# The seam between token mixing and the feed-forward stage: last layer norm, gate logits, token lists and the order of VectorE in some pairs

## The edit

Only VectorE's own tile changes sides, and the order of work. In mixing, VectorE takes the logits of tile 1 alone, behind the whole layer norm, and TensorE those of tiles 0, 2 and 3; the block no longer waits for the store of z: GpSimd does, ahead of its first gather in the second block.

```diff
-        ON_DVE = 2
+        DVE_TILE = 1
+        PE_TILES = (0, 2, 3)
@@ sync
             sp.wait_ge(x1_out, 16 * B)
-            sp.wait_ge(z_out, 16 * B)
@@ scalar
             copy_late(B - 2, 6)
-            normalise(B - 1, 0)
             seed(OUT, B - 1, 1, slice(2, TT))
             copy_late(B - 2, 7)
+            normalise(B - 1, 0)
             normalise(B - 1, 1)
             normalise(B - 1, 2)
+            copy_late(B - 1, 0)
+            copy_late(B - 1, 1)
             normalise(B - 1, 3)
-            for i in range(2 * ON_DVE, CC):
+            for i in range(2, 2 * len(PE_TILES)):
                 copy_late(B - 1, i)
@@ vector
             def gate_rows(t):
+                dve.wait_ge(ln_ready[OUT], B + 1)
                 dve.wait_ge(z_ready, TT * (B - 1) + t + 1)
...
-            for t in range(ON_DVE):
-                gate_rows(t)
+            gate_rows(DVE_TILE)
@@ tensor
-            for i in range(2 * ON_DVE, CC):
+            for i in range(4):
                 transpose_late(B - 1, i)
-            for t in range(ON_DVE, TT):
-                route_late(B - 1, t)
+            route_late(B - 1, 0)
+            transpose_late(B - 1, 4)
+            transpose_late(B - 1, 5)
+            route_late(B - 1, 1)
+            route_late(B - 1, 2)
@@ second block, gpsimd
+            pool.wait_ge(z_out, 16 * z_stores)
             nc.gpsimd.indirect_dma_start(
                 rows0[:, 0], None, z_dram,
...
             pool.wait_ge(rehearsed, 16)
-            pool.wait_ge(index_ready, 1)
+            pool.wait_ge(first_ready, 1)
```

```diff
-            then(nc.vector.tensor_scalar(need[:], t0[:, :, NT - 1], -1.0, float(CAP), ALU.mult, ALU.add))
-            then(tt(t2[:], t0[:], totals[:, 0], ALU.subtract))
-            then(tt(t3[:], t2[:], within[:, 0], ALU.add))
-            then(tt(t2[:], t1[:], totals[:, 1], ALU.subtract))
-            then(tt(t0[:], t2[:], within[:, 1], ALU.add))
+            nc.vector.tensor_scalar(need[:], ahead[:, 0, :, NT], -1.0, float(CAP), ALU.mult, ALU.add)
+            tt(t3[:], ahead[:, 0, :, 0:NT], within[:, 0], ALU.add)
+            then(tt(t0[:], ahead[:, 1, :, 0:NT], within[:, 1], ALU.add))
             need_b = need[:].unsqueeze(2).to_broadcast([P, E, NT])
-            then(tt(t1[:], t0[:], need_b, ALU.is_lt))
+            tt(t1[:], t0[:], need_b, ALU.is_lt)
+            then(tt(best_of[:], t0[:], need_b, ALU.min))
             then(tt(t2[:], t1[:], masks[:, 1], ALU.mult))
-            then(tt(wins[:], t2[:], masks[:, 0], ALU.add))
-            then(tt(t1[:], t0[:], need_b, ALU.min))
-            then(tt(t2[:], t3[:], t1[:], ALU.add))
-
-            then(nc.vector.tensor_scalar(t1[:], wins[:], float(-N), float(N), ALU.mult, ALU.add))
-            then(tt(slot_u[:, 0], t2[:], t1[:], ALU.add))
+            tt(wins[:], t2[:], masks[:, 0], ALU.add)
+            then(nc.vector.scalar_tensor_tensor(t0[:], t3[:], float(N), best_of[:], ALU.add, ALU.add))
+            then(nc.vector.scalar_tensor_tensor(slot_u[:, 0], wins[:], float(-N), t0[:], ALU.mult, ALU.add))
...
+            def first_index():
+
+                dve.wait_ge(slots_ready, 1)
+                found = bank[4][:, 0:LIMBS * ST].rearrange("p (l s) -> p l s", s=ST)
+                then(nc.vector.tensor_scalar(tok_f[:, 0], found[:, 0], float(P), None, ALU.mult))
+                then(tt(index[:, 0], tok_f[:, 0], found[:, 1], ALU.add))
+                nc.vector.engine_nop().then_inc(first_ready, 1)
...
-            one_hot(0, first_hot)
             payloads(0, first_slot_hot, first_payload)
+            for part in range(4):
+                one_hot(0, first_hot, part, 4)
+            first_index()
             read_lists(0)
```

In all pairs but the first of an expert, VectorE's order moves the one-hot parts and the last pair's first v_lo behind the second combine:

```diff
                 if more:
                     w_sums(n + 1)
-                hot_part(0)
                 next_w(0)
                 next_w(1)
-                hot_part(1)
                 next_w(2)
                 if not more:
                     split_h(e, 0)
@@
                     read_lists(p // 2)
+                combine(e, p, 1)
                 if not more:
                     split_v(e, 0)
-                combine(e, p, 1)
-                if not more:
                     split_h(e, 1)
-                hot_part(2)
+                hot_part(0)
+                hot_part(1)
                 next_w(4)
                 combine(e, p, 2)
+                hot_part(2)
                 hot_part(3)
                 next_w(5)
```

More of the change, by code:

```diff
@@ L39, in at_least, with token_mixing @@
     engine.wait_ge(semaphore, value)
-def token_mixing(nc, x, v, time_decay, time_first, w_gate, b_gate, out, z_dram, logits, ident):
+def token_mixing(nc, x, v, time_decay, time_first, w_gate, b_gate, out, z_dram, z_out, logits, ident):
     B, T, C = x.shape
@@ L90, in token_mixing @@
         shift = sb("shift", [P, 2, TT])
-        lg_sb = sb("lg_sb", [P, 2, E])
+        lg_sb = sb("lg_sb", [P, E])
         ps_dn = ps("ps_dn", [P, 2, 2, T])
@@ L100, in token_mixing @@
         x1_out = sem("x1_out")
-        z_out = sem("z_out")
         par_in = sem("par_in")
@@ L158, in token_mixing, with late_tile @@
         late_at = {}
-        late = [(B - 2, i) for i in range(CC)] + [(B - 1, i) for i in range(2 * ON_DVE, CC)]
+        late = [(B - 2, i) for i in range(CC)] + [(B - 1, i) for i in range(2 * len(PE_TILES))]
         for key in late:
             late_at[key] = sum(1 for other in late[:late.index(key) + 1] if on_dve(*other) == on_dve(*key))
[L163 to L169, removed]
+        def late_tile(b, j):
+            return PE_TILES[j] if b == B - 1 else j
         def wait_late(engine, b, i):
@@ L412, in copy_late @@
             def copy_late(b, i):
-                act.wait_ge(zt_ready, late_done(b, i))
-                at_least(act, lg_done, routed(b, i // 2) - 1)
+                act.wait_ge(zt_ready, CC * b + i + 1)
+                at_least(act, lg_done, TT * b + i // 2 - 1)
                 nc.scalar.copy(z_t[:, i // 2 % 2, 4 * (i % 2):4 * (i % 2) + 4].rearrange("p c n -> p (c n)"),
@@ L561, in gate_rows @@
             def gate_rows(t):
+                dve.wait_ge(ln_ready[OUT], B + 1)
                 dve.wait_ge(z_ready, TT * (B - 1) + t + 1)
                 for e in range(E):
-                    used = x_sb[:, (B - 3) % XB, e] if t else v_sb[:, (B - 1) % 2, e]
-                    nc.vector.scalar_tensor_tensor(used, z_buffer(B - 1)[:, t], 1.0, gate[:, e], ALU.mult, ALU.mult,
-                                                   accum_out=lg_sb[:, t, e:e + 1]).then_inc(gate_done, 1)
+                    nc.vector.scalar_tensor_tensor(v_sb[:, (B - 1) % 2, e], z_buffer(B - 1)[:, t], 1.0, gate[:, e],
+                                                   ALU.mult, ALU.mult,
+                                                   accum_out=lg_sb[:, e:e + 1]).then_inc(gate_done, 1)
             for tiles in (range(0, 2), range(2, TT)):
@@ L575, in _ @@
             dve.wait_ge(gate_in, 16)
-            for t in range(ON_DVE):
-                gate_rows(t)
+            gate_rows(DVE_TILE)
             bias = bg_sb[:].unsqueeze(2)
             n = TT * B
[L581 to L585, removed]
+            own = n - TT + DVE_TILE
+            dve.wait_ge(gate_done, E)
+            nc.vector.tensor_tensor(logits[:, :, own:own + 1], lg_sb[:].unsqueeze(2), bias, ALU.add
+                                    ).then_inc(logits_out, 1)
+            dve.wait_ge(lg_done, n - 1)
             lg = ps_lg[:, 0:n * E].rearrange("p (n e) -> p e n", e=E)
[L587 to L590, removed]
+            for lo, hi in ((0, own), (own + 1, n)):
+                nc.vector.tensor_tensor(logits[:, :, lo:hi], lg[:, :, lo:hi],
+                                        bias.to_broadcast([P, E, hi - lo]), ALU.add).then_inc(logits_out, 1)
             dve.wait_ge(logits_out, 3)
@@ L669, in transpose_late @@
             def transpose_late(b, i):
-                pe.wait_ge(z_ready, TT * b + i // 2 + 1)
-                if i == 0 or (b == B - 1 and i == 2 * ON_DVE):
+                t = late_tile(b, i // 2)
+                pe.wait_ge(z_ready, TT * b + t + 1)
+                if i == 0:
                     pe.wait_ge(dn_ready, CC * B if b == B - 1 else CC * B - 1)
@@ L675, in transpose_late @@
                     wait_late(pe, b, i - 2)
-                elif b == B - 1:
-                    wait_late(pe, B - 2, 4 + i % 4)
+                elif b == B - 1 and i < 2:
+                    wait_late(pe, B - 2, 6 + i)
+                elif b == B - 1 and i >= 4:
+                    wait_late(pe, b, i - 4)
                 for c in range(4):
@@ L680, in transpose_late, with route_late @@
                     last = nc.tensor.transpose(late_bank(b, i)[:, c * P:(c + 1) * P],
-                                               z_buffer(b)[:, i // 2, k * P:(k + 1) * P], ident[:])
+                                               z_buffer(b)[:, t, k * P:(k + 1) * P], ident[:])
                 last.then_inc(zt_ready, 1)
-            def route_late(b, t):
```

(60 more changed lines are left out.)

## The program it belongs to

```python
x = x + wkv(time_decay, time_first, layernorm(x), ctx)          # 8 x 512 x 1024
flat_x = layernorm(x).reshape(4096, 1024)                       # z in the kernel
logits = flat_x @ Wg + bg                                       # 4 experts
top_vals, top_idx = top_k(logits, 2)
probs = softmax(logits with all but the top 2 at -inf)
for i in range(4):
    sel_p, sel_idx = top_k(where(i in top_idx, probs[:, i], -inf), 1024)
    h = gelu(flat_x[sel_idx] @ W1[i])                           # 1024 x 4096
    out = out.at[sel_idx].add(h @ W2[i] * sel_p)                # 1024 x 1024
```

## The kernel as it stood

| what | us |
|---|---|
| median of 3 runs (lowest, highest) | 3019.77 (3015.45, 3021.45) |
| profiled execution, its own time | 3022.84 |
| its span | 3021.1 |
| TensorE busy in the span | 2778.9 |
| last batch of mixing: store of z, issue to landing | 8.7 |
| start of the second block | 424.8 |
| prefix scans start, first one-hot starts | 464.25, 469.85 |
| VectorE's last payload product of the first list ends | 476.41 |
| later_hot, one part of four | 1.2 |

### Its profile

The page is one execution under the profiler, slowest core; times in us unless marked ns, Lnnn a source line. Parts: engine busy times, 40 slices in busy tenths (PEclk is TensorE's granted clock), DMA queues, the critical chain, the costliest instruction groups (busy, mean ns, idle before and its releaser), DMA issues.

```text
span 3021.1 us, 35618 instructions
## 1 busy us (share of the span) xinstructions
PE 2778.9 (92%) x12828; PEld 2325.7 (77%) x12828; DVE 2260.4 (75%) x2495; ACT 1362.4 (45%) x2001; POOL 1409.4 (47%) x961
## 2 busy tenths in 40 slices
PE   3577745999999999999999999999999999999998
PEld 2577744788888888888888888888888788888886
DVE  7999877877687777676777776676777666668775
ACT  5788723344453434444544344445443344444332
POOL 5989733335572243355533443456333333346333
PEclk9666656999999999999999999999999999999999
DMA  4444332356755555466744464566454644454445
GB/s 167 168 181 171 150 119 70 132 180 226 248 186 177 176 140 171 151 220 213 248 170 169 133 188 150 202 224 243 161 188 140 164 154 153 154 202 164 150 152 113
DMA packets 251467, 518.76 MB, mean 172 GB/s; under 512 B 16544, under 2 KB 82080, under 8 KB 251168
## 3 DMA queue, kind: packets, MB, share of 16 engines
q1 hardware_dynamic: 237328, 482.42, 45.9%
q0 software_dynamic: 13968, 34.08, 5.2%
HBM read 326.66 MB, written 189.79 MB: 171 GB/s over the span
## 4 chain that ended last, share of the span: by engine, by line
PE 77%; DMA 3%; DVE 3%; POOL 2%; issue 1%; ACT 0%; SPq 0%; DVEq 0%; ACTq 0%; POOLq 0%
PE bank L1877 25%; PE bank L1879 25%; PE bank L1878 25%; PE bank L1870 1%; DMA x_ring<-x_rows 1%; DMA b_first<-in_L_ffn_W_dram 1%; POOL out_dram L1267 1%; DVE over L1496 0%; DVE counts L1538 0%; DMA raw<-in_L_ffn_W_dram 0%; DVE w_sum L1496 0%; DVE w_lo L1496 0%; DMA h_lo<-h_rows 0%; DVE hp L1496 0%; DMA raw<-z_rows,index 0%
## 5 line engine op out<-in xcount | busy, mean ns | idle before, releaser
L1877 PE MATMUL bank<-x_hi,w_hi 128*128 128x512 f32 x1792 | 701.3, 391 | 5.6 <-DVE hp L1496 4.9
L1877 PE MATMUL bank<-v_hi,h_hi 128*128 128x512 f32 x1792 | 700.7, 391 | 0.0
L1879 PE MATMUL bank<-x_hi,w_lo 128*128 128x512 f32 x1792 | 698.5, 390 | 0.0
L1878 PE MATMUL bank<-x_lo,w_hi 128*128 128x512 f32 x1792 | 698.5, 390 | 0.0
L1879 PE MATMUL bank<-v_hi,h_lo 128*128 128x512 f32 x1792 | 697.7, 389 | 0.0
L1878 PE MATMUL bank<-v_lo,h_hi 128*128 128x512 f32 x1792 | 697.3, 389 | 0.0
L1496 DVE TENSOR_TENSOR h_lo<-h_lo,h_hi 128x1024 fp32r<-128x1024 f32 x224 | 334.4, 1493 | 200.8 <-ACT h_hi L1323 200.7
L1323 ACT CAST h_hi<-h_lo 128x1024 fp32r<-128x1024 f32 x224 | 235.4, 1051 | 478.7 <-DMA h_lo<-h_rows 478.4
L1877 PEld LDWEIGHTS bank<-x_hi,w_hi 128*128 128x128 f32 x1792 | 337.3, 188 | 78.6 <-issue 7.8
L1879 PEld LDWEIGHTS bank<-x_hi,w_lo 128*128 128x128 f32 x1792 | 337.1, 188 | 70.1
L1878 PEld LDWEIGHTS bank<-x_lo,w_hi 128*128 128x128 f32 x1792 | 337.4, 188 | 69.5
(11 more groups left out here) (201 smaller groups left out, 4113.5 us busy)
## 6 DMA issues: line engine op xcount, KB each, us to landing
h_lo<-h_rows SPq DMA_DIRECT2D x224, 512.0 KB, 4.1
raw<-in_L_ffn_W_dram SPq DMA_DIRECT2D x64, 1024.0 KB, 5.5
h_rows<-hs SPq DMA_DIRECT2D x64, 1024.0 KB, 4.2
b<-in_L_ffn_W_dram SPq DMA_DIRECT2D x120, 512.0 KB, 6.0
h_rows<-hp SPq DMA_DIRECT2D x64, 768.0 KB, 3.4
x_ring<-x_rows SPq DMA_DIRECT2D x84, 256.0 KB, 5.7
x_sb<-in_x_dram SPq DMA_DIRECT2D x32, 512.0 KB, 5.5
v_sb<-in_ctx_dram SPq DMA_DIRECT2D x32, 512.0 KB, 9.3
```

The lines of the kernel that those rows point to most:

```text
L1877: nc.tensor.matmul(out, lh, rh, start=first, stop=False, skip_group_check=True)
L1878: nc.tensor.matmul(out, lh, rl, start=False, stop=False, skip_group_check=True)
L1879: return nc.tensor.matmul(out, ll, rh, start=False, stop=stop, skip_group_check=True)
```

## A guess before measuring

The prediction took the serial stretch between the last batch of mixing and the first gathered rows as the limit, not TensorE; 8 + 1.3 + 1.5 + 2.4 + 1 = 14.2 us gave about 3006 us, range 2999 to 3013.

## Measured

The kernel needs nearly the same time, 0.33% less.

The changed kernel took 3008.81 us (median of 7 runs, 3007.04 to 3017.68) beside 3019.77 us of the kernel before in the same session; the ratio is 0.9967 (95% interval 0.9955 to 0.998), about 10 us less. Timed once more, against other runs of the kernel before, it gave 0.9969 (0.9957 to 0.998).

What follows compares the result with a forecast made beforehand.

Steps and rivals of the forecast that it cites:

- the shorter tail: Tail of mixing: holding back the gate products and taking the store's landing off the stage's end saves 8 us.
- The first half of the step: Tail of mixing: gate products held until the layer norm is through; tile 3 normalised about 409, z store issued near 409.5.
- The second half: Tail of mixing: from near 406, three routes at about 2 us and six transposes on TensorE end the stage near 416.
- The landing of the store, taken off the end of the stage: End of mixing: the z store's landing, 8.7 us after issue, no longer ends the stage; part of the 8 us.
- Slots and first list: Scans to one-hot work: fewer operations and waits save 1.3 of 4.6 us; last product to first gather shrinks by 1.5 us.
- payloads first: Before the first gather: payloads first and the one-hot list in four parts cut 3.2 us by 1.5 us.
- Pair 1: Pair 1: TensorE's 2.9 us wait for a combine behind two one-hot parts shrinks by about 2.4 us.
- the step that failed: Reordered pairs: 2.4 us gained in pair 1, with nothing subtracted in the sum for later waits.
- The prediction's way to a slower end: Seven reordered pairs: work behind combines makes TensorE wait 2.9 us in each, giving 3029 us; chance of slower 0.03.
- The pairs 15: Four pairs 15: the combine no longer follows the wait for W2, saving 1 us in all.

## Looking back

### Why the prediction was right, and where its terms were off

The predicted 3006 us lies near the measured 3008.81 us, and its main mechanism was right: work was taken out of the serial path between mixing and the first expert. The sum of 14.2 us was too large, and its terms were off in both directions.

**The main cause is the shorter serial path, and its largest single part is the tail of mixing.** The prediction put the shorter tail at 8 us; from the last statistics to the second block the trace shows 17.38 us instead of 23.34, 6.0 us less, and in five profiled executions with the changed mixing 14.55 to 20.49 us, 5.2 us less on average (18.05 against 23.2). With the mixing block alone put back, the kernel ran at 0.9998 of the time before (0.9986 to 1.001), so that at most 4.2 us of gain were left. The first half of the step was right and is shown: with nothing but a wait that holds VectorE's gate products until the layer norm is through, GpSimd's small steps fell from 1.81 to 0.19 us and the stage from 23.34 to 20.22 us. This agrees with the Trainium skill, GPSIMD Engine Reference, Specifications, by which GpSimd shares its SBUF interfaces with VectorE and the two contend when a VectorE instruction has two SBUF inputs, as the gate products have.

The second half, that three routes (the 16 small matmuls of a tile's gate logits) at about 2 us each end the stage near 416, was mis-sized. Those 2 us are the time of a route at the full clock (1.85 us). In the profiled execution the granted clock was at half from 413.7 on, with 26 matmuls to go, and the last two routes took 6.09 us and ended at 418.97; in another execution of the same kernel they took 3.63 us at the full clock and the tail 14.55 us, 8.8 less than before, about as forecast; in two executions of kernels with the same order of routes (one awaiting the store, one with the old order in the pairs) they took 6.83 us at half. So moving a tile from VectorE to TensorE, beyond holding the products back, was worth from 5.7 us to nothing in single executions (14.55 to 20.49, against 20.22 us with the wait alone). The Trainium skill, TensorE: Matmul & The Clock Gate, What's actually happening, has two levels of this clock, 1.2 and 2.4 GHz, and 6, 11 or 14 slow matmuls at the start of runs of one kernel. The trace agrees on the two levels and on the change from run to run, here in mid-kernel: 0, 26 and 32 of the 32 matmuls were at the lower one.

**The landing of the store, taken off the end of the stage,** was said to be part of those 8 us. It is worth nothing by itself: with the wait for the store put back in mixing the kernel took 3009.59 us, ratio 0.9968, against 0.9969 without it. The store lands at about 414.1 there, 5 us before the routes end. With the store going out this early, it makes no difference who awaits it.

**Slots and first list,** said to save 1.3 us by four fewer operations (the diff has three fewer, 9 instead of 12) and 1.5 us by payloads first, saved 1.42 us (start of the prefix scans to first list operation, 4.18 instead of 5.60) and 1.26 us (to the first gather, 8.51 instead of 9.77). From the start of the second block to the first transpose of the row sums it is 3.55 us less; the last 0.9 us, between gather and transpose, were not foreseen, and their cause stays open.

**Pair 1,** said to save 2.4 us by one-hot parts moved behind a combine, gave 3.4 us between the two profiles (from the first transpose of the row sums to the seventh matmul of its last product, 51.70 us instead of 55.13) and kept little of it. The wait of 2.9 us shrank to 0.6 us. But 1.2 us of the 3.4 are TensorE's clock: the seven matmuls behind the wait took 2.70 us before, most of them at half clock, and 1.46 us in the changed kernel. With the old order alone put back, the wait was there at the full clock and the same matmul came after 53.57 us, so that the order itself gave 1.9 us. And the step that failed is that nothing would be given back: the one-hot parts and the payload now follow the combines in a row, VectorE enters pair 2 late, and TensorE waits 0.9 us for a combine and 0.7 us for ScalarE's copy in pair 2, and 0.5 and 0.3 us for combines in pairs 4 and 6. The prediction's way to a slower end named just this cost and held it unlikely, as TensorE waited nowhere else before. With the old order alone put back, the first expert took 192.99 us to pair 8, with the new one 192.51 to 193.46, so nothing is shown to be kept; the 193.92 and 195.33 us of the two profiles without any of the second block's changes hold stretches of half clock behind the wait (mean granted clock 0.83 and 0.67 in the 10 us around it). The old order put back in pairs 3 and 5 alone took the waits of pairs 4 and 6 away and brought one of 0.2 us in pair 3; most of the cost, in pairs 1 and 2, follows pair 1's own list work.

**The pairs 15,** said to save 1 us, saved 3.1 us: a fixed stretch of matmuls across each of them takes 15.87 us in all instead of 18.97, and 18.22 with the old order put back. The combine stood behind the low part of W2's first block, which waits for a transfer; now it stands ahead.

The stages on average (tail, second block to the row sums, first expert to pair 8, pairs 15) give 5.2, 3.2, 1 and 2.8 us, 12 us in all; 10.0 and 9.4 us were measured, with intervals from 6 to 14. Against these averages the prediction had 4.2 us too much for the tail and pair 1 and 2.2 us too little for the lists and the pairs 15: that the total came out as near as it did is in part luck, and the 1 us for the first expert counts the half clock named above. One thing stays open, and with it how the gain divides between the tail and the second block: with the mixing of before, the second block's stages were 7 us shorter in the one profiled execution, yet the timed runs allow 4.2 us at most.

### What to carry to other kernels

When a small chain of one engine decides when data goes out, look at what the neighbouring engine runs beside it: GpSimd's step of 0.2 us became 1.8 us beside VectorE's products, and holding these back, with VectorE idle for 3.5 us, moved the store of z forward by 8. Before a tail is handed to TensorE, size it at the clock that the stretch may get, not at the one that a row happens to show: the same 32 matmuls took 3.63 or 6.83 us. Work put behind a wait does not vanish: ask whose queue it makes late next.

### What the runs showed of the hardware that was not expected

TensorE's granted clock was at half in the tail of mixing although the engine was busy throughout by the profile (5.27 of 5.30 us), and it fell at different points in two executions of the same code (granted clock 0.50 from 408 to 410 us and again from 413.7 in one; 0.50 from 404 to 406 us and 1.00 in the last two routes in the other). The routes there (matmuls of 4 columns) cost 0.11 us a matmul at the full clock (3.63 us for 32) and 0.21 us at half (6.83 us for 32). Around a wait of the same 2.9 us in pair 1 the clock fell in the kernel before with only the gate products held back and did not in the changed kernel with the old pair order. The two windows over that wait:

```profile
539.00:549.00 10.00, 7.15 (x20) 5.38 (x19) 8.62 (x15) 3.83 (x7) 0.00 (x0) 0.67 0.21 78
```

```profile
539.00:549.00 10.00, 7.11 (x32) 5.58 (x31) 8.61 (x12) 4.89 (x9) 2.03 (x2) 1.00 0.21 79
```

With the same idle time in these 10 us (TensorE busy 7.15 and 7.11) the one did 20 matmuls at a mean granted clock of 0.67, the other 32 at 1.00. And one transfer of x_ring took 11.79 us at a hand-over of the changed kernel with the old pair order, and one in the kernel before 11.63 us, where the median of the 84 in each trace is 5.7 to 6.2; behind the first of the two, matmuls took 0.43 us each instead of 0.23:

```profile
1128.09 11.79 DMA x_ring<-x_rows
1139.92 2.17 PE bank L1888 x8
1142.10 0.43 PE bank L1895
```

The hand-overs from expert to expert (79.6 to 87.0 us in all) make two profiled executions differ by more than most single parts of this change.
